# Attention on Trainium2: scores as two accumulating parts in halves of the array

### Which function is being tuned?

```python
Q = apply_rope(Q); K = apply_rope(K)
attn = jnp.einsum('bqhd,bkhd->bhqk', Q, K) * scale          # S = 2048, 16 heads
attn = jnp.where(causal, attn, NEG_INF)
attn = softmax(attn, axis=-1)
out = jnp.einsum('bhqk,bkhd->bqhd', attn, V)
```

### What was edited?

A head's six blocks become two parts of three blocks, each in one half of the partitions: even heads in rows 0 to 63, odd heads in rows 64 to 127; the two rows of the maximum stand behind the first part. Scores are two matmuls per head (50 and 48 rows) that accumulate in PSUM, alternating between the halves. All pieces use 48 rows in a half and take the diagonal block with them; units are always two pieces, one per half. The mask is added by matmuls of 64 rows and 128 columns, from split copies of the identity and the mask.

```diff
-HEAD_ROWS = ((0, 16, 32, 48, 64, 80), (64, 80, 96, 16, 32, 48))
-SHIFT_ROW = (96, 112)
-MAX_BASE = (0, 64)
+HALVES = 2
+HROWS = P // 2
+SPLIT = len(QPART) // HALVES
...
     def units_of(kt, qi):
-        w = min(TPS, qi - TPS * kt) * P
-        if w == 0:
-            out = []
-        else:
-            n = WIDE[w // P]
-            parts = [Piece(qi, kt, kt * ST, w, h, n) for h in range(0, HG, n)]
-            out = [parts[0:2], parts[2:4]] if n == 1 else [[part] for part in parts]
-        if qi < TPS * (kt + 1):
-            out.append([Piece(qi, TRI[qi >= LATE], qi * P, P, 0, HG)])
-        return out
+        w = min(TPS, qi - TPS * kt + 1) * P
+        n = PAIRS if PAIRS * w <= ST else 1
+        return [[Piece(qi, kt, w, z, a, n) for z in range(2)] for a in range(0, PAIRS, n)]
...
+            for half in range(2):
+                for whole, split in ((ident_b, ident_2), (mask_qk, mask_2)):
+                    for z in range(2):
+                        sp.dma_start(split[z * HROWS:(z + 1) * HROWS, half, :], whole[half * HROWS:(half + 1) * HROWS, :]) \
+                            .then_inc(halves_in, 16)
...
+            def rows_of(z, half):
+                return slice(z * HROWS, z * HROWS + SPLIT * HD + (MROWS if half == 0 else 0))
+
+            def pieces(unit, slot, turn):
+                qi, kt, w, _, _, n = unit[0][1]
+                if unit[0][1] in FIRST_OF:
+                    pe.wait_ge(qk_in[slot][kt], turn * (16 * LOADS))
+                diag = kt == qi // TPS
+                last = {}
                 for i in range(n):
-                    z, a = (h + i) % 2, (h + i) // 2
-                    rows = slice(MAX_BASE[z], MAX_BASE[z] + MAIN * HD) if n == 1 else slice(0, SHIFT_ROW[z])
-                    last = pe.matmul(ps_m[:, bank, i * w:(i + 1) * w], q_st[rows, slot, z, a, qi * P:(qi + 1) * P],
-                                     k_st[rows, slot, z, a, k0:k0 + w], start=(i == 0),
-                                     stop=(i == n - 1 and k0 != qi * P), skip_group_check=True)
-                if k0 == qi * P:
-                    last = pe.matmul(ps_m[:, bank, :], ident_b[:, :], mask_qk[:, :, :].rearrange("p h t -> p (h t)"),
-                                     start=False, stop=True, skip_group_check=True)
-                last.then_inc(m_done, 1)
+                    for idx, (_, _, _, z, a, _) in unit:
+                        rows = slice(z * HROWS, z * HROWS + SPLIT * HD)
+                        last[z] = pe.matmul(ps_m[:, idx % BANKS, i * w:(i + 1) * w],
+                                            q_st[rows, slot, 0, a + i, qi * P:(qi + 1) * P],
+                                            k_st[rows, slot, 0, a + i, kt * ST:kt * ST + w], start=(i == 0),
+                                            stop=(i == n - 1 and not diag), skip_group_check=True)
+                if diag:
+                    for i in range(n):
+                        for half in range(2):
+                            for idx, (_, _, _, z, a, _) in unit:
+                                rows = slice(z * HROWS, (z + 1) * HROWS)
+                                last[z] = pe.matmul(ps_m[:, idx % BANKS, (i + 1) * w - P:(i + 1) * w], ident_2[rows, half, :],
+                                                    mask_2[rows, half, :], start=False, stop=(i == n - 1 and half == 1),
+                                                    skip_group_check=True)
+                for z in range(2):
+                    last[z].then_inc(m_done, 1)
...
             def scores(g, u, slot, pair):
...
-                for hh in range(2):
-                    h = 2 * pair + hh
-                    rows = SHIFT_ROW[h % 2] + MROWS
-                    last = pe.matmul(ps_s[:, pair, hh, j * P:ST],
-                                     k_st[0:rows, slot, h % 2, h // 2, kc * P:(kc + 1) * P],
-                                     q_st[0:rows, slot, h % 2, h // 2, qt * ST + j * P:(qt + 1) * ST],
-                                     start=True, stop=True)
+                for half in range(HALVES):
+                    for z in range(2):
+                        rows = rows_of(z, half)
+                        last = pe.matmul(ps_s[:, pair, z, j * P:ST], k_st[rows, slot, half, pair, kc * P:(kc + 1) * P],
+                                         q_st[rows, slot, half, pair, qt * ST + j * P:(qt + 1) * ST],
+                                         start=(half == 0), stop=(half == HALVES - 1))
                 last.then_inc(scored, 1)
```

More of the change, by code:

```diff
@@ L48 @@
 KPART = (0, 1, 0, 2, 1, 0)
-MAIN = 3
-HEAD_ROWS = ((0, 16, 32, 48, 64, 80), (64, 80, 96, 16, 32, 48))
-SHIFT_ROW = (96, 112)
-MAX_BASE = (0, 64)
+HALVES = 2
+HROWS = P // 2
+SPLIT = len(QPART) // HALVES
 PARTS = ("high", "low")
@@ L616, in attention_stage @@
     LATE = TPS * (NQ - 1)
-    Piece = namedtuple("Piece", "qi col k0 w h n")
-    TRI = {True: NQ, False: NQ - 1}
-    WIDE = {1: HG, 2: HG // 2, 3: 1, TPS: 1}
+    Piece = namedtuple("Piece", "qi kt w z a n")
+    PAIRS = HG // 2
     def units_of(kt, qi):
-        w = min(TPS, qi - TPS * kt) * P
-        if w == 0:
-            out = []
-        else:
-            n = WIDE[w // P]
-            parts = [Piece(qi, kt, kt * ST, w, h, n) for h in range(0, HG, n)]
-            out = [parts[0:2], parts[2:4]] if n == 1 else [[part] for part in parts]
-        if qi < TPS * (kt + 1):
-            out.append([Piece(qi, TRI[qi >= LATE], qi * P, P, 0, HG)])
-        return out
+        w = min(TPS, qi - TPS * kt + 1) * P
+        n = PAIRS if PAIRS * w <= ST else 1
+        return [[Piece(qi, kt, w, z, a, n) for z in range(2)] for a in range(0, PAIRS, n)]
     UNITS = [unit for kt in reversed(range(NQ)) for qi in reversed(range(TPS * kt, NT)) for unit in units_of(kt, qi)]
@@ L712, in attention_stage @@
         ident, ident_b = C["ident"], C["ident_b"]
-        mask_qk = sb("mask_qk", [P, HG, P], BF16)
-        q_st = sb("q_st", [P, 2, 2, HG // 2, S], BF16)
-        k_st = sb("k_st", [P, 2, 2, HG // 2, S], BF16)
+        mask_qk = sb("mask_qk", [P, P], BF16)
+        ident_2 = sb("ident_2", [P, 2, P], BF16)
+        mask_2 = sb("mask_2", [P, 2, P], BF16)
+        q_st = sb("q_st", [P, 2, HALVES, PAIRS, S], BF16)
+        k_st = sb("k_st", [P, 2, HALVES, PAIRS, S], BF16)
         vs = sb("vs", [P, 2, NT, HG * VW])
         probs = sb("probs", [P, PSLOTS, HG, ST])
-        piece_late = sb("piece_late", [P, HG, TPS, NQ + 1])
-        piece_rest = sb("piece_rest", [P, HG, LATE, NQ])
+        piece_late = sb("piece_late", [P, PAIRS, 2, TPS, NQ])
+        piece_rest = sb("piece_rest", [P, PAIRS, 2, LATE, NQ - 1])
         nmax = [sb("nmax_late", [P, COUNT[0][0]]), sb("nmax_rest", [P, COUNT[1][0]])]
@@ L733, in attention_stage @@
         pool_own = sem("p2_pool_own")
+        halves_in = sem("p2_halves")
         qk_in = [[sem(f"p2_in{s}_{r}") for r in range(NQ)] for s in range(2)]
@@ L757, in load_region @@
                 for stack, side, which in ((k_st, 1, KPART), (q_st, 0, QPART)):
[L758 to L761, removed]
+                    for i, part in enumerate(which):
+                        src = qk_dram[ds(g, 1), side, part, :, cols].rearrange("o (a z d) t -> d z (o a) t", d=HD, z=2)
+                        for z in range(2):
+                            row = z * HROWS + i % SPLIT * HD
+                            sp.dma_start(stack[row:row + HD, slot, i // SPLIT, :, cols], src[:, z, :, :]) \
                                 .then_inc(qk_in[slot][r], 16)
@@ L775, in store_max @@
                     for h in range(HG):
-                        at = SHIFT_ROW[h % 2] + row
-                        sp.dma_start(q_st[at:at + 1, slot, h % 2, h // 2, q0 * P:(q0 + nq) * P],
+                        at = h % 2 * HROWS + SPLIT * HD + row
+                        sp.dma_start(q_st[at:at + 1, slot, 0, h // 2, q0 * P:(q0 + nq) * P],
                                      src[h * nq:(h + 1) * nq, l, :]).then_inc(max_in[slot][l], 16)
@@ L803, in body @@
                     load_v(g + 2, par)
-            sp.wait_ge(blank, 3)
+            sp.wait_ge(blank, 2)
+            load_region(0, 0, NQ - 1)
+            sp.wait_ge(init, 1)
+            for half in range(2):
[3 more added lines that the diff above has]
+                            .then_inc(halves_in, 16)
             for slot in range(2):
                 if slot == 1:
-                    sp.wait_ge(pool_own, 3)
-                for r in reversed(range(NQ)):
+                    sp.wait_ge(pool_own, 4)
+                    load_region(slot, slot, NQ - 1)
+                for r in reversed(range(NQ - 1)):
                     load_region(slot, slot, r)
@@ L827, in _ @@
         def _(pool):
[L828 to L838, removed]
+            pool.memset(mask_qk[:, :], 0.0).then_inc(pool_own, 1)
+            pool.wait_ge(pool_own, 1)
+            pool.affine_select(out=mask_qk[:, :], in_=mask_qk[:, :], compare_op=ALU.is_ge, fill=NEG, base=0,
```

(56 more changed lines are left out.)

### What did one profiled run look like?

One profiled execution on the slowest core, in us unless ns is written; L12 is line 12 of the kernel. 1 busy time (PEld: TensorE's weight loads), 2 busy tenths in 40 slices (PEclk: granted clock), 3 DMA queues, 4 the chain that ended last, 5 costly groups with the idle time before them and its releaser, 6 DMA issues. The chain is left out here.

```text
span 3537.2 us, 63832 instructions
## 1 busy us (share of the span) xinstructions
PE 3045.8 (86%) x18869; PEld 1684.4 (48%) x18948; DVE 2642.8 (75%) x4773; ACT 1560.0 (44%) x2096; POOL 968.5 (27%) x1132
## 2 busy tenths in 40 slices
PE   5884499999998989999899996675599999799998
PEld 3552133332332333333333323554488888677777
DVE  4885888887887878878788833877477777566666
ACT  1442066666665656666566673111244444211111
POOL 1775001111111111011110113777323232333332
PEclk8997599999999999999999997665799999899999
DMA  2775301111111121111211103553545454422222
GB/s 66 189 205 154 83 18 49 49 51 41 39 46 50 47 54 31 45 50 45 54 33 46 36 7 99 173 160 134 173 151 163 150 162 151 132 90 89 89 89 71
DMA packets 384983, 315.04 MB, mean 89 GB/s; under 512 B 111724, under 2 KB 371288, under 8 KB 384728
## 3 DMA queue, kind: packets, MB, share of 16 engines
q1 hardware_dynamic: 372440, 278.31, 27.2%
q0 software_dynamic: 12288, 33.57, 2.8%
HBM read 194.27 MB, written 116.92 MB: 88 GB/s over the span
## 5 line engine op out<-in xcount | busy, mean ns | idle before, releaser
L867 ACT ACTIVATE probs<-ps_s 128x1024 f32<-128x1024 f32 (+3 forms) x1280 | 1077.7, 895 | 734.7 <-PE ps_s L1015 733.9
L892 DVE TENSOR_REDUCE piece_rest<-ps_m 128x1 f32<-128x512 f32 (+3 forms) x1296 | 800.4, 665 | 128.9 <-PE ps_m L989 89.6
L892 DVE TENSOR_REDUCE piece_late<-ps_m 128x1 f32<-128x512 f32 (+3 forms) x944 | 594.6, 676 | 86.7 <-PE ps_m L989 45.2
L847 POOL TENSOR_SCALAR_AFFINE_SELECT probs<-probs 128x256 f32<-128x256 f32 x512 | 205.0, 406 | 1602.7 <-ACT probs L867 1597.6
L1015 PE MATMUL ps_s<-q_st,k_st 98*128 98x512 bf16 (+7 forms) x2560 | 604.6, 354 | 44.7 <-issue 24.8
L989 PE MATMUL ps_m<-k_st,q_st 48*128 48x512 bf16 (+5 forms) x3328 | 522.2, 322 | 126.3 <-DMA q_st<-qk_parts 47.5
L1031 PE MATMUL ps_o<-probs,vs 128*32 128x512 f32 (+3 forms) x5120 | 607.5, 547 | 14.1 <-POOL probs L847 6.1
L989 PEld LDWEIGHTS ps_m<-k_st,q_st 48*128 48x128 bf16 (+2 forms) x3328 | 199.4, 97 | 786.9 <-DVE piece_rest L892 340.7
L1015 PEld LDWEIGHTS ps_s<-q_st,k_st 98*128 98x128 bf16 (+1 forms) x2560 | 200.1, 99 | 331.1 <-issue 116.6
L1745 ACT ACTIVATE act_g<-ps_g 128x512 f32<-128x512 f32 x117 | 69.9, 597 | 279.7 <-PE ps_u L1837 279.7
L2029 ACT ACTIVATE act_g<-ps_g 128x512 f32<-128x512 f32 x96 | 57.1, 595 | 295.9 <-PE ps_u L2129 244.6
(11 more groups left out here) (228 smaller groups left out, 5057.2 us busy)
## 6 DMA issues: line engine op xcount, KB each, us to landing
qk_parts<-parts SPq DMA_DIRECT2D x128, 192.0 KB, 2.8
k_st<-qk_parts SPq DMA_DIRECT2D x768, 32.0 KB, 1.8
q_st<-qk_parts SPq DMA_DIRECT2D x768, 32.0 KB, 1.8
x_r<-expert_rows SPq DMA_DIRECT2D x39, 512.0 KB, 4.5
expert_made<-made SPq DMA_DIRECT2D x39, 512.0 KB, 2.9
x_in<-in_L_attn_x_dram SPq DMA_DIRECT2D x32, 512.0 KB, 4.7
v_ones<-v_out SPq DMA_DIRECT2D x64, 256.0 KB, 4.7
vs<-v_ones SPq DMA_DIRECT2D x64, 256.0 KB, 3.5
```

The source lines that it names most:

```text
L847: pool.affine_select(out=block_now, in_=block_now, compare_op=ALU.is_ge, fill=0.0, base=0, pattern=[[0, 2], [1, P]], channel_multiplier=-1 ...
L867: act.activation(probs[:, u % PSLOTS, 2 * pair:2 * pair + 2, j * P:ST], ps_s[:, pair, :, j * P:ST], ACT.Exp, scale=SCALE).then_inc(exp_don ...
L892: v.tensor_reduce(dst, ps_m[:, bank, 0:n * w].rearrange("p (n w) -> p n w", n=n), AX.X, ALU.max) \
```

### How long did it take before?

| what | value |
|---|---|
| time, median of 3 runs | 3543.25 us (3541.63 to 3543.59) |
| profiled execution | 3538.94 us, span 3537.2 us |
| mean granted TensorE clock | 0.921 of full speed |
| TensorE busy | 3045.8 us (86%) |
| VectorE busy | 2642.8 us (75%) |
| ScalarE busy | 1560.0 us (44%) |
| scores, 2560 matmuls | 604.6 us busy |
| pieces, 3328 matmuls | 522.2 us busy |
| values, 5120 matmuls | 607.5 us busy |
| piece maxima, 1296 + 944 reductions on VectorE | 800.4 + 594.6 us busy |
| the late maxima are turned 16 times | from 422.8 to 2039.2 us |

### What happened to the run time?

Run time went down by 1.6%.

The changed kernel takes 3484.37 us (median of 4 runs, 3483.55 to 3485.34) against 3543.16 us before: 58.8 us less, ratio 0.9836 with a 95% interval of 0.9824 to 0.9848. The profiled execution took 3484.02 us (span 3482.3).

The account below looks back on a forecast made before the run. TensorE and VectorE were both taken as nearly full, paying only where TensorE alone holds up. Of 154 us TensorE time saved, VectorE's waits could return about 140; half, 70 us, was expected: 3473 us, range 3415 to 3540.

Parts of the forecast that it names:

- a change of tiling: TensorE in attention, four times a position: each costs about 0.11 to 0.13 us; the two between pieces and scores vanish.
- the two halves of the scores: Scores as two half-height pairs per head pair: as many column passes as before if the halves overlap; four scores need 853 ns.
- the way to a slower kernel that the forecast feared: Successive score pairs in the same halves can't hide weight loads: adds 256 us, less 154, near 3645 us; slower 0.13.
- 0.24 us in each of 640 positions, 154 us of TensorE time: TensorE's saving in attention from the two vanished changes of tiling per position, little of it on the path alone.
- Diagonal pieces: Diagonal pieces, now in halves, save a little more TensorE time and give it back to short mask matmuls; no size given.
- VectorE would hide about half: Full attention positions become bound by VectorE, diagonal ones still wait for ScalarE and GpSimd; half of about 140 us, 70, expected.
- four reductions: VectorE in a full position: four reductions of 0.65 us make 2.6 us, which then bounds the position.
- The sum of 70 us: Expected total gain: half of the about 140 us that VectorE waits for pieces and masks.
- 140 us of VectorE's waits: VectorE's waits for pieces and masks: three rows sum to 106 us in 1200, about 140 over 1617 us; returnable at most.

### Why the forecast held, and which of its terms were off

The forecast was 3473 us, 70 us less than before; measured were 3484.4 us, 58.8 less. The kernel became faster because scores and pieces now run in one tiling of TensorE, so that two of four changes of tiling in each position are gone. With the scores alone put back to full height, 52 of the 59 us went again (3536.5 against 3484.4 us). The late maxima are turned once a group; of the 66 us that the change gains between the second and the last of these late turns, 47 went, and the rest of the 52 is a longer start. That the change brought 59 us and not twice that is mainly VectorE: with its reductions of the pieces halved in both kernels, which leaves half of the keys out, the same change is worth 115.7 us (3506.5 to 3390.8).

Below, an interval is the time from one late turn to the next, one group long. It is undisturbed when no jump back of TensorE's loop falls in it and it is not one of the four that were longer before. A full position has scores of 512 columns with a pair of 512-column pieces on either side.

- The forecast put a change of tiling at 0.11 to 0.13 us and let two of four vanish. Both held, with the price at the lower end or below: with VectorE's reductions halved, the full position went from 2.62 to 2.41 us. The two cost 0.09 us (pieces to scores) and 0.11 us (scores to pieces), and the position lost 0.21 us, not 0.24. The Trainium skill, "TensorEngine Tiling (Array Packing)", section "Tiling Modes", says that changing the mode drains the engine; the trace agrees in that each change costs time.
- The forecast had the two halves of the scores overlap. They do: eight half-height matmuls of 512 columns take 0.87 us to the next start, against an estimate of 0.853 us for four passes at one column a cycle and 2.4 GHz. Between values, where both kernels change the tiling, half-height scores take 0.97 us to the next start like the full-height ones. So the way to a slower kernel that the forecast feared, weight loads left exposed for 256 us, did not come.
- "0.24 us in each of 640 positions, 154 us of TensorE time" was too large. With VectorE's reductions halved the undisturbed interval lost 6.5 us, 98 us over fifteen groups with pieces beside them; the last group's 40 positions have none. The scores alone account for 5.3 of the 6.5 us, worth 0.21 us in some 25 of a group's 40 positions (an estimate from the two). The 115.7 us are more than 98 as they hold about 15 us of shorter pauses at the jumps.
- Diagonal pieces were said to save a little and to give it back to the mask matmuls. With pieces and masks in halves and the scores put back, the undisturbed interval stayed at 104.8 us, and with VectorE's reductions halved it lost 1.2 us. At the start of the stage, where TensorE makes nothing but pieces, they cost time: 9.1 us instead of 6.5 for a run of diagonal ones.
- That VectorE would hide about half held: of 6.5 us in an undisturbed interval 3.0 showed. One term behind it was mis-sized, in a way that happened to help: four reductions were put at 0.65 us each, 2.6 us, which would have left a full position of 2.61 us nothing. Back to back they follow one another every 0.62 us, 2.49 us for four, and the position went to 2.50. The same page of the Trainium skill, section "Performance Considerations", says that tiling speeds up TensorE but not the evacuation of PSUM; the trace agrees, with twelve reductions in 7.47 us without a gap while TensorE's second pieces come 0.94 us behind the scores, and 0.87 with the reductions halved.
- The sum of 70 us was half of 140 us of VectorE's waits, and the half was a guess. The 140 counted three kinds of wait and left out a fourth, 18.7 us in 1200, for late pieces behind their mask. Of all four, 35 us in 1200 went, 47 over the 1617 us in which maxima run: a third of 140, not half. The undisturbed gain agrees with it, 3.0 us an interval and 42 us over 14. So that the total came within 11 us of the forecast is in part luck: 42 us are the forecast's mechanism. The rest came with shorter pauses at the jumps (17.6 us) and with four intervals that were 1.6 us longer before, less 6.7 us lost at the start.
- Not in the forecast at all: at TensorE's jump back to the start of its loop it paused twice before (2.0 to 2.9 us each) and once after (3.0 to 3.8 us). With TensorE's loop written out in both kernels these pauses are gone and the change is worth 43.7 us, so some 15 of the 59 us go with the pauses and not with the tiling. With the scores put back and pieces and masks in halves there is one pause too, so the second one went with the pieces and masks, or with the changed length of the program. The Trainium skill, "Runtime: NRT & Kernel Launch", section "Instruction fetch mechanics", says that a taken branch to a place outside the fetched window must wait for a fetch; that the pauses go with the jump agrees with it. Why there are two of them in one program and one in the other was not tried.

What stays open: before, four intervals without a jump took 1.6 us longer than the undisturbed ones, 6 us in all. They do not come of TensorE's jump (with it written out they were still there), and they are gone with the pieces in halves.

### What carries over to other kernels?

Where short matmuls of different tilings alternate, count the changes of tiling: here the two that went cost 0.09 and 0.11 us, and splitting a contraction of 98 rows into two accumulating halves that run side by side cost nothing (0.97 us for the scores between values in either form). Before adding up what TensorE saves, take the start-to-start time of the engine that empties its banks in a saturated stretch: the new position can't be shorter than that. And when a change alters the length of a program that loops, look at the jumps of both traces before the whole difference is put down to the idea.

### What did the runs show of the hardware?

After a pause at the jump the granted clock of TensorE fell; in the changed kernel it was 1.00 in the 10 us before the stretch shown. Before, 1094 to 1104 us, behind two pauses of 2.5 and 2.9 us, and then the changed kernel, 1077 to 1087 us, behind one of 3.75 us:

```profile
1094.00:1104.00 10.00, 8.90 (x47) 3.09 (x48) 4.88 (x10) 3.88 (x4) 0.00 (x0) 0.64 0.23 59
```

```profile
1077.00:1087.00 10.00, 8.84 (x85) 3.00 (x87) 6.08 (x12) 4.31 (x5) 0.00 (x0) 0.83 0.23 60
```

In the same 10 us TensorE ran 47 matmuls at 0.64 and 85 (in part shorter ones) at 0.83; part of the time went at the lower of its two levels, 1.2 GHz. An interval with a jump took more than its pauses: 7.7 us more than an undisturbed one before, with 5.0 us of pauses on average, and 4.2 us more after, with 3.3 us. How much of the excess is the lower clock was not measured apart; without TensorE's jumps, where VectorE pauses by itself, the same intervals still took 4.2 us more before and 4.7 after.

VectorE's reductions of 128 x 512 from PSUM are listed with a mean of 0.68 us, but follow one another every 0.62 to 0.64 us (12 in 7.47 us, 16 in 10.08 and 10.17 us): the listed duration is not the price in a saturated stretch.
